# Interleaved stacks, six part buffers and another order ahead of the first attention in a four-layer cross-attention kernel

## What was changed

The rows of a stack are written in turns: copy i of a 32-row part goes to rows i, i + 3, i + 6, ... of rows 0 to 95 instead of rows 32 i to 32 i + 31, for q and k of layers 0, 2 and 3. Four more part buffers lie in the four tiles of exponentials (`pt`), which the attention uses later; layers 0 and 3 go through all six, layer 2 through three, layer 1 through two, and each waits for its own former user. At the start, q's weight takes the second slot and v's the third, x is loaded ahead of both, all four k products come ahead of the transposes of x, the v products go into the woven part, and the key rows are set before the first q. The copies of k1, k2 and k3 of layer 0 are issued behind those of q0, q1 and q2. The load of `o` of layer 0 waits for the first scores, and that of `k` of layer 3 for a step of layer 2's maxima. The low half of v's weight is made by VectorE; that of q's was made by GpSimd and is now VectorE's too.

```diff
@@ -46,7 +46,6 @@
 RING = 2
-PARTS = 2
@@ -82,7 +81,7 @@
-WEIGHTS = [(0, "k"), (0, "v"), (0, "q"), (0, "o"), (1, "kv")] + mlp_weights(0) + [(1, "q"), (3, "vc"), (1, "o")]
+WEIGHTS = [(0, "k"), (0, "q"), (0, "v"), (0, "o"), (1, "kv")] + mlp_weights(0) + [(1, "q"), (3, "vc"), (1, "o")]
 WEIGHTS += [(2, "k"), (2, "v"), (2, "q"), (2, "o"), (3, "k"), (3, "q"), (3, "v"), (3, "o")]
@@ -115,11 +114,11 @@
-WOVEN = ("q0 k3 q1 v2 q2 v3 q3",
+WOVEN = ("q0 q1 v0 q2 v1 q3 v2 v3",
          "q0 q1 v3 v1",
          "k0b q0 v4 k1 q1 k1b k2b q2 k2 v5 v6 q3 v7")
-FIRST = (13, 15, 12, 20)
+FIRST = (15, 15, 12, 20)
 EARLY = (16, 10, 16, 16)
@@ -180,7 +179,7 @@
             steps += [("part", k(u), c) if c < NC - 1 else k(u) for u in range(2)]
-        steps += [("stats", 0, "x"), v(0), ("norm", 0, "x"), v(1), ("keys",)] + turns_between([("xT", 0, "z", c) for c in range(NC)], [k(2)])
+        steps += [k(2), ("stats", 0, "x"), ("norm", 0, "x"), k(3)] + [("xT", 0, "z", c) for c in range(NC)] + [("keys",)]
         steps += in_parts(woven, early(done), FIRST[n])
@@ -278,6 +277,7 @@
+LOADS = {(0, "o"): ("score", 0, 0, 0), (3, "k"): ("emax", 2, 1, 0, 0, 0)}
 LATE = {(2, "q"): ("xT", 2, "z", 0), (3, "v"): ("part", ("k", 3, 0, 1), 0), (3, "down0"): ("up", 3, 0, 0), (3, "up2"): ("up", 3, 0, 1)}
@@ -292,12 +292,12 @@
         if i < WSLOTS:
-            here = steps.index((("ctx", 0), ("k", 0, 0, 0), ("xT", 0, "z", 0))[i])
+            here = steps.index((("ctx", 0), ("xT", 0, "z", 0), ("part", ("q", 0, 0), 0))[i])
         elif weight in LATE:
             before = uses(*WEIGHTS[FORMER[i]]) if FORMER[i] is not None else [("heads", 3, LAYERS[3].units - 1)]
-            freed = max(j for j, s in enumerate(steps) if s in before) + 1
+            freed = max(j for j, s in enumerate(steps) if s in before or s == LOADS.get(weight)) + 1
             here = freed
@@ -338,6 +338,32 @@
+PARTS_OF = ((0, 1, 2, 3, 4, 5), (0, 1), (0, 1, 4), (0, 1, 2, 3, 4, 5))
+def parts_used():
+    used = {}
+    for L in LAYERS:
+        attention = STEPS.index(("score", L.n, 0, 0))
+        steps = [s for s in STEPS if s[0] in ("q", "k") and s[1] == L.n]
+        before = [s for s in steps if STEPS.index(s) < attention]
+        used.update({s: PARTS_OF[L.n][i % len(PARTS_OF[L.n])] for i, s in enumerate(before)})
+        last = used[before[-1]]
+        used.update({s: (last + 1 + i) % 2 for i, s in enumerate(steps[len(before):])})
+    return used
+PART_OF = parts_used()
+STACKS_AT = {("k", 0, 1, 0): (), ("k", 0, 2, 0): (), ("k", 0, 3, 0): (),
+             ("q", 0, 0): (("q", 0, 0), ("k", 0, 1, 0)), ("q", 0, 1): (("q", 0, 1), ("k", 0, 2, 0)),
+             ("q", 0, 2): (("q", 0, 2), ("k", 0, 3, 0))}
 def order(kinds):
@@ -383,8 +409,9 @@
         qs1 = [ks[:, 1, i] for i in range(2)]
-        parts = [(sb(f"part_full{i}", [P, S]), sb(f"part_high{i}", [P, S])) for i in range(PARTS)]
+        parts = [(sb(f"part_full{i}", [P, S]), sb(f"part_high{i}", [P, S])) for i in range(2)]
         pt_at, pt = place("pt", [P, PTB, 2, S])
+        parts += [(pt[:, i, 0, :], pt[:, i, 1, :]) for i in range(PTB)]
         rden = sb("rden", [P, S])
@@ -423,7 +450,7 @@
         m8 = sb("m8", [1, S], U8)
-        m32 = pt[32:33, 0, 0, :].bitcast(I32)
+        m32 = wide[32:33, 0, 0, :].bitcast(I32)
         mcolk = sb("mcolk", [P, NT])
@@ -477,7 +504,7 @@
         hi_done, lo_done = sem("hi_done"), sem("lo_done")
-        split_stacked = [sem(f"split_stacked{i}") for i in range(PARTS)]
+        split_stacked = [sem(f"split_stacked{i}") for i in range(2 + PTB)]
         krows_in, rows1_in = sem("krows_in"), sem("rows1_in")
@@ -527,7 +554,21 @@
         def part_of(step):
-            return (N_QK[step] - 1) % PARTS
+            return PART_OF[step]
+        def wait_part_free(eng, step):
+            former = [s for s in N_QK if part_of(s) == part_of(step) and N_QK[s] < N_QK[step]]
+            if former:
+                wait_split_stacked(eng, former[-1])
+            if part_of(step) >= 2 and step[1]:
+                eng.wait_ge(pv_done, last_pv(unit_at(step[1] - 1, LAYERS[step[1] - 1].units - 1)))
+        def wait_pt_stacked(eng, n, slot):
+            steps = [s for s in N_QK if s[1] == n and part_of(s) == 2 + slot]
+            if steps:
+                wait_split_stacked(eng, steps[-1])
         def wait_split_stacked(eng, step):
@@ -678,7 +719,7 @@
         def low_on(i):
-            return "vector" if WEIGHTS[i][1][:2] in ("up", "do") or i < 2 or WEIGHTS[i] == (3, "v") or WEIGHTS[i] == (2, "q") else "gpsimd"
+            return "vector" if WEIGHTS[i][1][:2] in ("up", "do") or i <= 2 or WEIGHTS[i] == (3, "v") or WEIGHTS[i] == (2, "q") else "gpsimd"
         def low_count(i, c):
@@ -750,15 +791,20 @@
                 sp.dma_start(cols[:, :], A["cols"]).then_inc(cols_in, 16)
-                load_weights(sp, 1)
-                load_row(0, "v0")
                 sp.dma_start(x[:, :, :], tokens(A["x"])).then_inc(x_in, 16)
-                load_weights(sp, 2)
                 sp.dma_start(m8[:, :], A["mask8"]).then_inc(keymask_in, 16)
                 sp.dma_start(m8c[:, :], A["mask8_cols"]).then_inc(keymask_in, 16)
-                for step in STEPS:
+                load_weights(sp, 1)
+                load_weights(sp, 2)
+                load_row(0, "v0")
+                for step in [each for s in STEPS for each in STACKS_AT.get(s, (s,))]:
                     kind, n = step[0], step[1] if len(step) > 1 else None
+                    if kind == "keys":
+                        sp.wait_ge(const_set, 6)
+                        sp.wait_ge(keymask_set, 1)
+                        fill_key_rows()
                     if kind == "ctx_in":
@@ -780,7 +826,6 @@
                         g = unit_at(n, 2 * u) if (kind, n) == ("q", 1) else unit_at(n, u)
-                        hd = L.hd
                         wait_unit_buffers(sp, g, kind)
@@ -792,13 +837,6 @@
                                 fill(k_slot(3, u, half)[97:99], 64, krow3_in[u])
-                        if step == ("q", 0, 0):
-                            load_row(1, "o0")
-                            load_row(2, "v1")
-                            sp.wait_ge(const_set, 6)
-                            sp.wait_ge(keymask_set, 1)
-                            fill_key_rows()
                         low, high = parts[part_of(step)]
@@ -810,7 +848,7 @@
                                 stack = q_of(g) if kind == "q" else k_slot(n, u, step[3])
-                                sp.dma_start(stack[hd * i:hd * (i + 1)].bitcast(F32), part[:, 0:wide_of(step)]
+                                sp.dma_start(stack[i:L.row:L.copies].bitcast(F32), part[:, 0:wide_of(step)]
                                              ).then_inc(split_stacked[part_of(step)], 16)
@@ -822,6 +860,10 @@
                         g = unit_at(n, u)
+                        if (n, u) == (0, 1):
+                            load_row(1, "o0")
+                            load_row(2, "v1")
                         wait_moved(sp, step)
@@ -1283,10 +1325,7 @@
                         wait_ring_full(act, step)
-                        former = [s for s in N_QK if N_QK[s] == N_QK[step] - PARTS]
-                        if former:
-                            wait_split_stacked(act, former[0])
+                        wait_part_free(act, step)
                         if n == 2:
@@ -1313,6 +1352,9 @@
                             act.wait_ge(pv_done, PV_OF[i - PTB])
+                        if i < PTB + SINDEX[("score", n, 0, 0)]:
+                            wait_pt_stacked(act, n, i % PTB)
                         nc.scalar.activation(pt[:, i % PTB], score_banks[:, 2 * (i % 2):2 * (i % 2) + 2, :],
```

## The program it belongs to

```python
x = layer0(x, ctx, mask_BxS2_bf1)    # 16 heads of 32; x = x + o(attn(LN(x), ctx)); x = x + MLP(LN(x)), 512 -> 2048 -> 512
x = layer1(x, ctx, mask_Bx1xSxS2)    # 32 heads of 16, 8 kv heads; x = LN(x + o(attn(x, ctx) with an added mask))
x = layer2(x, ctx, mask_BxS2_bf1)    # 16 heads of 32; x = x + tanh(gate) * o(attn(x, LN(ctx)))
x = layer3(ctx, x, mask_BxS2_ik0)    # 16 heads of 32; keys from ctx and x (1024), queries from x; MLP; + x

# in each layer:
q, k, v = h @ q_w + q_b, c @ k_w + k_b, c @ v_w + v_b
attn = softmax(q @ k.T * scale, with the layer's mask)
out = (attn @ v) @ o_w + o_b
```

## Baseline

| | us |
|---|---|
| median of 3 runs | 820.25 (817.96 to 823.56) |
| the profiled execution | 831.58 |
| its span on the slowest core | 829.8 |
| TensorE busy (matmuls) | 707.2 |
| VectorE busy | 434.4 |
| ScalarE busy | 377.3 |
| GpSimd busy | 164.8 |

### Profiler output for the unedited kernel

The page is one execution under the profiler, slowest core; times in us unless marked ns, Lnnn a source line. Parts: engine busy times, 40 slices in busy tenths (PEclk is TensorE's granted clock), DMA queues, the critical chain, the costliest instruction groups (busy, mean ns, idle before and its releaser), DMA issues.

```text
span 829.8 us, 10158 instructions; the slowest of 8 cores (806.0 to 829.8 us)
## 1 busy us (share of the span) xinstructions
PE 707.2 (85%) x3648; PEld 451.7 (54%) x3648; DVE 434.4 (52%) x816; ACT 377.3 (45%) x507; POOL 164.8 (20%) x144
## 2 busy tenths in 40 slices
PE   5748999999999968888888886888998589898698
PEld 3536433488888743333332564643356476555597
DVE  3706574257744276576764452665433462662573
ACT  5311364405233317687787343166623214663441
POOL 1413411112110450010231011645101201300100
PEclk9766788877999979899998998799999889999699
DMA  8497500038223521010300146890008955600440
GB/s 230 117 132 129 116 2 2 1 110 229 94 101 105 173 90 52 2 53 7 96 2 2 32 90 118 123 186 7 2 2 142 121 78 159 104 2 1 152 152 26
DMA packets 38479, 69.35 MB, mean 84 GB/s; under 512 B 3358, under 2 KB 6111, under 8 KB 38432
## 3 DMA queue, kind: packets, MB, share of 16 engines
q1 hardware_dynamic: 23120, 38.83, 25.0%
q10 hardware_dynamic: 15312, 29.89, 11.8%
HBM read 40.75 MB, written 0.52 MB: 50 GB/s over the span
## 4 chain that ended last, share of the span: by engine, by line
PE 58%; DMA 13%; DVE 12%; ACT 7%; issue 6%; POOL 2%; SPq 2%; DVEq 0%; ACTq 0%; POOLq 0%
PE bank L963 8%; PE bank L964 7%; PE bank L965 7%; PE score_banks L1112 6%; PE bank L1163 5%; PE bank L1081 5%; PE bank L1165 4%; ACT pt L1316 3%; DMA ks<-part_full 3%; PE bank L1142 3%; PE score_banks L1205 3%; PE score_banks L1206 3%; PE score_banks L1204 3%; DMA w<-in_o 3%; DMA qs<-nm_lo 2%
## 5 line engine op out<-in xcount | busy, mean ns | idle before, releaser
L1316 ACT ACTIVATE pt<-score_banks 128x1024 f32<-128x1024 f32 x160 | 160.1, 1020 | 93.4 <-PE score_banks L1112 79.1
L1491 DVE TENSOR_REDUCE mcol<-score_banks 128x2 f32<-128x1024 f32 x48 | 57.3, 1224 | 69.5 <-PE score_banks L1071 69.0
L1508 DVE TENSOR_REDUCE mcol<-bank 128x1 f32<-128x512 f32 x96 | 64.7, 686 | 52.8 <-PE bank L1081 51.2
L1278 ACT ACTIVATE w_high<-w 128x512 fp32r<-128x512 f32 (+1 forms) x116 | 67.1, 616 | 49.8 <-DMA w<-in_o 15.7
L890 POOL TENSOR_TENSOR part_full<-part_full,part_high 128x512 fp32r<-128x512 f32 (+1 forms) x33 | 40.2, 1218 | 249.4 <-ACT part_high L1301 249.4
L1505 DVE CUSTOM_DVE_ANT_0 bank<-bank,wide 128x512 f32<-128x512 f32 x108 | 73.5, 708 | 29.1 <-PE bank L1081 28.5
L963 PE MATMUL bank<-x_high,w_high 128*128 128x512 f32 (+1 forms) x208 | 78.0, 375 | 3.3 <-ACT rden L1338 1.9
L964 PE MATMUL bank<-x_high,w_low 128*128 128x512 f32 (+1 forms) x208 | 76.9, 370 | 0.0
L965 PE MATMUL bank<-x_low,w_high 128*128 128x512 f32 (+1 forms) x208 | 76.4, 367 | 0.0
L700 POOL TENSOR_TENSOR w_low<-w,w_high 128x512 fp32r<-128x512 f32 (+1 forms) x48 | 59.0, 1245 | 73.8 <-ACT w_high L1278 73.5
L1163 PE MATMUL bank<-pt,v 128*32 128x512 f32 (+1 forms) x512 | 59.4, 537 | 1.3 <-ACT pt L1316 0.7
(11 more groups left out here) (167 smaller groups left out, 1304.3 us busy)
## 6 DMA issues: line engine op xcount, KB each, us to landing
ks<-part_high SPq DMA_DIRECT2D x36, 256.0 KB, 5.8
w<-in_up ACTq DMA_DIRECT2D x7, 1024.0 KB, 6.5
w<-in_down ACTq DMA_DIRECT2D x6, 1024.0 KB, 5.4
qs<-part_high SPq DMA_DIRECT2D x20, 256.0 KB, 7.2
ks<-part_full SPq DMA_DIRECT2D x18, 256.0 KB, 7.0
w<-in_o ACTq DMA_DIRECT2D x4, 1024.0 KB, 9.1
w<-in_q ACTq DMA_DIRECT2D x3, 1024.0 KB, 5.6
w<-in_v ACTq DMA_DIRECT2D x3, 1024.0 KB, 5.4
```

The source lines that it names most:

```text
L1278: nc.scalar.activation(high_of[SLOT[i]][:, c, 0:width(i)], weight_slot(i)[:, c, :], ACT.Copy).then_inc(w_high_done, 1)
L1316: nc.scalar.activation(pt[:, i % PTB], score_banks[:, 2 * (i % 2):2 * (i % 2) + 2, :], ACT.Exp, scale=L.scale).then_inc(exp_done, 1)
L1508: ins = nc.vector.tensor_reduce(col, bank[:, :], AX.X, ALU.max)
```

## Measured

The edit saved 5.1% of the run time.

The kernel went from 821.9 us (median of 4 runs beside those of the changed kernel, 817.96 to 825.29) to 780.06 us (779.32 to 781.41): a ratio of 0.9494, with a 95% interval of 0.9445 to 0.9543, or about 42 us less. The profiled execution took 780.77 us, and its slowest core has a span of 778.6 us. The profiled execution of the kernel before, 831.58 us, lies about 10 us above its median, with a granted clock of TensorE of 0.893 on cores 4 to 7 against 0.920 on cores 0 to 3 (medians), so where the two profiles are compared, cores 0 to 3 are given as well.

What follows compares the result with a forecast made beforehand. TensorE was taken to be held up by stack transfers ahead of attention in layers 0, 2 and 3. Savings of 8 plus 3, 5 and 4 us, together 20 us, gave 800 us, range 786 to 815 us.

Steps and rivals of the forecast that it cites:

- The stacks hold TensorE up, and spread rows speed them up: Ahead of attention in layers 0, 2 and 3, TensorE waits on stack transfers; 96-partition rows should near the loads' 224 GB/s.
- the least certain step: Stack rows spread over 96 partitions instead of 32 should let a transfer go nearer to the loads' rate.
- the loads' rate: 224 GB/s at a DMA share of 0.88 for loads alone, against 131 GB/s at 0.96 between 40 and 60 us.
- The sum, 8 and 3 us of idle time in layer 0, 5 in layer 2 and 4 in layer 3: Saved: 8 of 10.3 us plus 3 for x, 5 of 7.8 and 4 of 6.4, together 20 us.
- the 11 us of layer 0: In layer 0, 8 of 10.3 us of TensorE's idle time plus 3 of the wait for x were to go.
- the terms of layers 2 and 3: 5 of 7.8 us idle at 510 to 530 us, and 4 of 6.4 at 640 to 660 us, were to go.
- What is saved is idle time alone: Whole kernel: no arithmetic is removed and v moves back into the woven part, so only idle time counts, 20 us.
- x, the order and the six buffers take waits away: Waits for x (13.52 us), stacks (11.05, 10.43) and o (10.01) go through earlier loads, new order and six buffers.
- The way to the other side: Spread rows no faster, k1 to k3 stacks late at first maxima: 10 us lost, 830 us; slower by over 1%: 0.07.

## Review

### Why the direction was right and the size was half

The main cause of the 42 us is the rate of the stack transfers, put to use by the new order. Copies of q and k that go to rows 0, 3, 6, ... of 96 instead of to blocks of 32 rows move at 235 GB/s with full transfer queues instead of 129 GB/s (131 in the stretch behind it), in the same stretch, core and order of issues. With the blocks put back and all else as changed the kernel took 831.28 us instead of 780.06; with the spread rows alone in the kernel before it took 807.26 instead of some 820. So the parts don't add up: the new buffers and order cost 11 us with the blocks and save 27 us with the spread rows.

- **The stacks hold TensorE up, and spread rows speed them up: right.** It was called the least certain step, and it is the one that all the rest hangs on. With two copies spread over rows 0 to 63 and the third in rows 64 to 95 the kernel took 826.46 us at 133 and 134 GB/s: going over more rows is not enough, and every transfer that was fast reaches rows on both sides of row 64. The Trainium skill, page "SBUF — State Buffer", section "Door 1: The DMA port swizzle", states that rows 0 to 63 reach no more of the memory's ports than rows 0 to 31, and that rows 64 and up reach the other half. The half spread agrees with it, 133 and 134 GB/s against 129 and 131 for blocks. The page's rate for eight of the sixteen ports, an asymptote of about 218 GB/s, was not reached here: 129 to 134 GB/s at full queues, and this measurement decides for copies from one place of the on-chip memory to another. The forecast named the loads' rate as the one to come near to, 224 GB/s in the first 20 us; copies of the first stack were issued in that stretch too, so it was not a rate of loads alone.
- **The sum, 8 and 3 us of idle time in layer 0, 5 in layer 2 and 4 in layer 3: the step that failed.** The time fell by 42 us and not by 20. On cores 0 to 3 the stage up to the first scores became 13.7 us shorter, layer 2 16.3 and layer 3 13.9 (medians), and TensorE's idle time made 11.9, 9.8 and 9.1 us of that. So the 11 us of layer 0 had about the right size, and the terms of layers 2 and 3 came out at about twice what was forecast. They were taken from the idle time of one 20 us stretch for each layer, 7.8 and 6.4 us, of which a part was to come back. More idle time went than these stretches held, so the stacks held TensorE up outside them too. TensorE's idle time over the whole span fell by 30.5 us on these cores (124.1 to 93.6), and by 28.6 on the median of all eight (123.2 to 94.6).
- **"What is saved is idle time alone": wrong, and the other part of the same failure.** The sum had the matmuls at nothing. The same 3648 matmuls took 16.7 us less on cores 0 to 3 (692.2 to 675.5 us) and 19.5 us less on the median of all eight (697.3 to 677.8), since they ran at a higher granted clock: in layer 2 a stretch at 0.83 became one at 1.00, and 40 to 55 us into the run core 4 got 0.95 instead of 0.80. At the half clock a matmul over 512 columns shows 0.43 us in the chain, at full clock 0.23. The clock rose where TensorE waited less: from 40 to 60 us the slowest core was busy for 15.13 us at 0.89, against 9.71 us at 0.72 before. That the one brought the other is likely but not shown, as no run took the clock by itself.
- **x, the order and the six buffers take waits away: right, but not each by itself.** Spread rows and six buffers in the old order took 804.29 us: the buffers add nothing there, and the new order with them 24 us. The new order with two buffers, and with the copies of k1 to k3 issued early again, took 788.9 us; the four more buffers and the later issue are worth some 8 of these 24, ahead of the first attention, where the first scores came at 79.6 us without and 69.8 us with them. In layers 2 and 3 they are worth nothing: 126.3 and 193.2 us without, 126.8 and 192.8 with them. Loading o of layer 0 and k of layer 3 early again left the time at 780.56 us, although layer 2 then took 131.0 us: some 4 us of its gain come with the late load of k, and a higher clock elsewhere made up for them.
- **The way to the other side, spread rows that move no faster, so that k stacks queue behind q and come late to the first maxima, with 10 us lost there, 830 us: its condition was not met, and where it was, its price came out by luck.** With blocks in the new order, the case of slow transfers, the kernel took 831.28 us. But the products that find the maxima began some 12 us earlier than in the kernel before (46.3 to 49.6 us against 57.8 to 61.2), and the first scores 6.6 us earlier. Most of what was lost lay in the attention of layer 0, which six of eight cores went through at a granted clock of 0.77 or 0.78 in 77.2 to 78.3 us, while the other two, at 0.96 and 0.94, took 68.7 and 69.8 us.
- **The metric is the slowest core.** With the spread rows alone the median core already stood at 791.9 us, but one core reached 807.4. Its attention took 76.8 us at a granted clock of 0.81 (69.1 us at 1.00 on another core, both clocks from 100 to 130 us), and its MLP and layer 1 took 325.2 us at 0.85, where the median core took 312.1. In the changed kernel no core took more than 68.6 us for that attention. Why a core falls to 0.81 in one run and not in another stays open; no run here took the clock by itself.

### What to carry to other kernels

Look at the GB/s beside the DMA share. Here a full share at 129 to 134 GB/s meant that the rows of the destination, and not the bytes, were the limit, and copies into 32-row blocks could be written in turns over rows on both sides of 64 with the same number of transfers. An order that lets the producers run ahead pays only when the transfers behind them can follow; the same order took 831.28 us here with copies in blocks, and 780.06 with spread rows. In a sum of saved time, count the clock of the stretches around an idle gap too, and follow a bottleneck through its whole stage rather than through one window.

### What was not expected of the hardware

- The DMA share says how long the engines were occupied and not what they moved: 1.08 at 131 GB/s and 1.07 at 235 GB/s, for the same copies of 256 KB.
- Besides full and half speed, stretches of 30 us and more show a granted clock of 0.81 throughout, with matmuls over 512 columns at 0.26 us instead of 0.23. In the kernel before, cores 6 and 7 stood at 0.81 from 100 to 130 us while cores 4 and 5 of the same die stood at 1.00; from 540 to 630 us cores 4 and 5 stood at 0.81 and cores 6 and 7 at 0.98. With the spread rows alone, cores 0 and 1 stood at 0.81 from 100 to 130 us, and cores 2 and 3 of their die at 1.00. The Trainium skill, page "TensorE: Matmul & The Clock Gate", section "Seeing it yourself", tells of a peak-current limit at 13/16 that takes a whole die. The level agrees (13/16 is 0.8125), but in these rows two cores of a die had it and two hadn't. The times count from each core's own start, and no view shows whether the cores of a die started together.
